# A graph layer and a mixture of experts on one core: picks on the logits with one softmax at the end, normed rows kept with the nodes, the second bias added by VectorE, and scatters of two batches taking turns

### What is the reference?

```python
h   = layernorm(x)
msg = silu(layer_norm(silu([h[ei], h[ej], d2] @ mW1 + mb1)) @ mW2 + mb2)
agg = segment_sum(msg, ei)
x1  = x + h + silu([h, agg] @ uW1 + ub1) @ uW2 + ub2
tok = layernorm(x1)
probs  = softmax(tok @ router_w.T)
rw, re = top_k(probs, 2);  rw = rw / max(rw.sum(), 1e-12)
out = x1 + tok + sum over the two picks e of rw_e * (gelu(tok @ w1[e] + b1[e]) @ w2[e] + b2[e])
```

### Which lines change?

Batches become 2, 3, eight of 5, 3 and 2 blocks. Picks are made on the logits; Exp, the sums and the shares are made once, for all blocks, at the end of `update`. The normed rows are written into `node_rows` itself, whose rows get four more columns for the row numbers, and the scatters read from there. The numbers of the first pick are written once by ACT; ACT rewrites them for the second pick, batch by batch, when the first scatters of that batch have landed. POOL issues the first scatters of a batch in turn with the second scatters of the batch before. POOL makes roots for two blocks at a time. The logits are copied at the head of ACT's step. Expert weights are split every second step. The second bias is loaded into all partitions (1 MB) and added by DVE when it takes the output from PSUM; its matmuls go. The residual is remade in `experts` by ACT from the normed row, the mean and the spread, one block per step. `combine` is joined to `experts`: SP itself waits for the scatters of `y_rows`, then loads. The block that cleared semaphores goes; the clear stands at the head of POOL's stream in `messages`.

```diff
+SIZES = [2, 3] + [BATCH] * 8 + [3, 2]
+BATCHES = [(sum(SIZES[:b]), size) for b, size in enumerate(SIZES)]
...
-            with nc.Block() as block:
-                @block.gpsimd
-                def _(pool):
-                    pool.sem_clear(range(used[0].num, used[-1].num + 1))
...
 def messages(nc, dram, node_rows, ident, kept, used):
         @block.gpsimd
         def _(pool):
+            pool.sem_clear(range(used[0].num, used[-1].num + 1))
...
 def update(...):
         @block.sync
-                    sp.dma_start(b2[:], t["L0_ffn_b2"]).then_inc(biases_in, 16)
+                    sp.dma_start(w["b2"][:], t["L0_ffn_b2"].rearrange("(o e) n -> o e n", o=1).broadcast_to([P, E, D])
+                                 ).then_inc(biases_in, 16)
...
         @block.gpsimd
+            def send_second(b, i):
+                if i == 0:
+                    hold(pool, second_named, b + 1)
+                send(BATCHES[b][0] + i, 1, second_landed)
             for n in range(STEPS):
-                if due(n - 5):
-                    normal(n - 5)
+                if due(n - 6) and n % 2 == 0:
+                    normal(n - 6)
...
                 for b, (s, size) in enumerate(BATCHES):
+                    i = n - (s + size - 1 + SEND)
+                    if not 0 <= i < size:
+                        continue
                     if i == 0:
-                        name_rows(b, 0)
+                        pool.wait_ge(first_named, 1)
                         hold(pool, placed, b + 1)
+                    send(s + i, 0, first_landed[b % 2])
+                    if b:
+                        count = BATCHES[b - 1][1]
+                        for j in range(count):
+                            if j == i - 1 or (i == size - 1 and j >= i):
+                                send_second(b - 1, j)
-                    if i == size:
-                        pool.wait_ge(first_landed[b % 2], landed(b, 2))
-                        name_rows(b, 1)
...
         @block.scalar
             for n in range(STEPS):
+                g = n - 9
+                if due(g):
+                    act.wait_ge(l_ready, g + 1)
+                    nc.scalar.activation(logits[0:BIN, g, :], ps_l[0:BIN, 0:E], ACT.Copy).then_inc(l_kept, 1)
...
-                b = batch_at(n, 10)
-                    act.wait_ge(shifted, b + 1)
-                    nc.scalar.activation(p, p, ACT.Exp).then_inc(exp_ready, 1)
+                b = batch_at(n, SEND + BATCH)
+                if b is not None:
+                    s, size = BATCHES[b]
+                    act.wait_ge(first_landed[b % 2], landed(b, 2))
+                    nc.scalar.activation(node_rows[0:BIN, s:s + size, D:D + 1].bitcast(I32),
+                                         ids[0:BIN, 1, s:s + size].rearrange("p (b o) -> p b o", o=1), ACT.Copy
+                                         ).then_inc(second_named, 1)
...
         @block.vector
-                    nc.vector.tensor_scalar(token[0:BIN, g % HELD, 0:D], x1[0:BIN, q, :], mv[0:BIN, q, 0:1],
-                                            rstd[0:BIN, q, :], ALU.subtract, ALU.mult).then_inc(h2_ready, 1)
+                    nc.vector.tensor_scalar(node_rows[0:BIN, g, 0:D], x1[0:BIN, g % R, :], mv[0:BIN, g, 0:1],
+                                            rstd[0:BIN, g:g + 1], ALU.subtract, ALU.mult).then_inc(h2_ready, 1)
...
-                    nc.vector.tensor_tensor(node_rows[0:BIN, g, :], token[0:BIN, g % HELD, 0:D], x1[0:BIN, g % R, :],
-                                            ALU.add).then_inc(sum_ready, 1)
-                b = batch_at(n, 14)
+                b = batch_at(n, 13)
                     set_places(b)
-                b = batch_at(n, 12)
+                b = batch_at(n, 11)
                     pick(b, 1)
                     count(b)
-                    set_shares(b)
-                b = batch_at(n, 11)
-                    softmax(b)
-                    pick(b, 0)
                 b = batch_at(n, 10)
-                    shift_logits(b)
+                    pick(b, 0)
...
 def experts(...):
         @block.sync
+            for r in range(X):
+                sp.wait_ge(y_sent[r], 32 * len(range(r, T, X)))
+            for n in range(BINS):
+                if n >= F:
+                    sp.wait_ge(second_added, n - F + 1)
+                for k in range(2):
+                    at = k * ROWS + n * BIN
+                    sp.dma_start(y_back[0:rows(n), n % F, k, :], dram["y_rows"][at:at + rows(n), :]
+                                 ).then_inc(y_in[n % F], 16)
...
         @block.scalar
+                if n < BINS:
+                    nc.scalar.activation(node_rows[0:BIN, n, 0:D], node_rows[0:BIN, n, 0:D], ACT.Identity,
+                                         bias=spread["mv"][0:BIN, n, 0:1], scale=spread["gain"][0:BIN, n:n + 1]
+                                         ).then_inc(base_ready, 1)
...
         @block.tensor
-                        pe.matmul(to, w["ones2"][:], w["b2_parts"][:, ds(e, 1), :].rearrange("p o n -> p (o n)"),
-                                  start=True, stop=False)
...
         @block.vector
-                    nc.vector.tensor_copy(y[:, k % Y].rearrange("p i n -> p (i n)"), ps_y[k % 2][:]
+                    nc.vector.tensor_tensor(y[:, k % Y], ps_y[k % 2][:].rearrange("p (i n) -> p i n", i=2),
+                                            w["b2"][:, ds(expert(dve, k), 1), :].broadcast_to([P, 2, D]), ALU.add
                                           ).then_inc(y_kept, 1)
```

More of the change, by code:

```diff
@@ L52 @@
 ROUND = 1.5 * 2 ** 23
+FAR = 3e38
 ROWS = BINS * BIN
@@ L134, in gnn_ffn @@
                 w["b1"] = weights.enter_context(nc.sbuf_tensor("b1", [P, KC, EXPERTS], F32))
[L135 to L139, removed]
+                w["b2"] = weights.enter_context(nc.sbuf_tensor("b2", [P, EXPERTS, D], F32))
+                update(nc, t, dram, node_rows, ident, w, shares, spread, tile_e, tile_off)
+                experts(nc, dram, node_rows, ident, w, shares, spread, tile_e, tile_off, out)
 def nodes_and_sort(nc, t, dram, node_rows, ident, kept):
@@ L1246, in _, with update @@
             pipeline(dve, step, 7, turns=1)
-def update(nc, t, dram, node_rows, ident, w, shares, tile_e, tile_off):
+def update(nc, t, dram, node_rows, ident, w, shares, spread, tile_e, tile_off):
     R, TURNED = 4, 2
@@ L1366, in batch_at @@
             return None
-        def batch_of(g):
-            return [b for b, (s, size) in enumerate(BATCHES) if s <= g < s + size][0]
         def landed(b, n):
@@ L1558, in _ @@
                                          ).then_inc(w_hi_ready, 1)
-                if n == 40:
-                    act.wait_ge(consts, 9)
-                    nc.scalar.activation(w["ones2"][:], ones[0:2, :], ACT.Copy)
+            act.wait_ge(shifted, 1)
+            nc.scalar.activation(prob[0:BIN], prob[0:BIN], ACT.Exp).then_inc(exp_ready, 1)
+            act.wait_ge(lead_ready, 1)
+            nc.scalar.activation(best[0:BIN], best[0:BIN], ACT.Exp).then_inc(exp_ready, 1)
         @block.tensor
@@ L1682, in pick @@
                 if k == 0:
-                    then(nc.vector.scalar_tensor_tensor(out=p, in0=h, scalar=-2.0, in1=p, op0=ALU.mult, op1=ALU.add))
+                    then(nc.vector.scalar_tensor_tensor(out=left[0:BIN, 0:size, :], in0=h, scalar=-FAR, in1=rows,
+                                                        op0=ALU.mult, op1=ALU.add))
             def count(b):
@@ L1700, in count @@
                 add.then_inc(hot_ready, 1)
-            def set_shares(b):
-                s, size = BATCHES[b]
-                tot = total[0:BIN, 0:size]
-                then(nc.vector.tensor_tensor(tot, best[0][0:BIN, 0:size], best[1][0:BIN, 0:size], ALU.add))
-                then(nc.vector.tensor_scalar(tot, tot, 1e-12, None, ALU.max))
-                then(nc.vector.reciprocal(low[0:BIN, 0:size], tot))
-                for k in range(2):
-                    sh = nc.vector.tensor_tensor(shares[0:BIN, k, s:s + size], best[k][0:BIN, 0:size],
-                                                 low[0:BIN, 0:size], ALU.mult)
-                then(sh)
             def set_places(b):
@@ L1862, in experts, with rows @@
         y_kept = sem("y_kept")
+        y_in = [sem(f"y_in{r}") for r in range(F)]
+        base_ready = sem("base_ready")
+        first_added = sem("first_added")
+        second_added = sem("second_added")
+        stored = sem("stored")
         y_sent = [sem(f"y_sent{r}") for r in range(X)]
         block = ctx.enter_context(nc.Block())
+        def rows(n):
+            return BIN if n < BINS - 1 else LAST
         def due(k):
@@ L1890, in _ @@
                         y[:, k % Y, i, :], None).then_inc(y_sent[k % X], 16)
-            for r in range(X):
-                pool.wait_ge(y_sent[r], 32 * len(range(r, T, X)))
         @block.scalar
```

279 lines of the change are left out of this document (118 added, 161 removed).

### What did one profiled run look like?

How to read it: one execution, slowest core, us unless ns; L and a number is a source line. 1 busy time by engine, 2 the same in 40 slices (tenths; PEclk the granted TensorE clock), 3 DMA queues, 4 the chain that set the end, 5 groups by cost and what they waited for, 6 DMA issues and landing times. The chain is left out here.

```text
span 2776.3 us, 63585 instructions
## 1 busy us (share of the span) xinstructions
PE 2101.6 (76%) x14268; PEld 1900.3 (68%) x14269; DVE 2131.2 (77%) x6895; ACT 1683.1 (61%) x3780; POOL 1775.9 (64%) x2320
## 2 busy tenths in 40 slices
PE   0000793039999999999999999999999788369980
PEld 0000682029999999999999999999998566258870
DVE  9993572229999999999999999999997477535546
ACT  5430120128888888888888888888886354145540
POOL 0007777568878878788788787887885256624440
PEclk9999996559999999999999999999999888679995
DMA  4000352012222222222222222222222533334428
GB/s 155 0 1 10 95 145 59 10 55 74 74 71 73 72 71 72 72 72 72 72 72 72 72 72 72 72 72 72 72 72 49 165 106 116 110 96 127 123 96 277
DMA packets 146161, 229.56 MB, mean 83 GB/s; under 512 B 33939, under 2 KB 102213, under 8 KB 145936
## 3 DMA queue, kind: packets, MB, share of 16 engines
q0 software_dynamic: 60672, 139.93, 17.3%
q1 hardware_dynamic: 76352, 80.66, 9.6%
q10 hardware_dynamic: 9040, 7.85, 0.9%
HBM read 166.37 MB, written 61.73 MB: 82 GB/s over the span
## 5 line engine op out<-in xcount | busy, mean ns | idle before, releaser
L1039 POOL DMA_INDIRECT rows<-b_rows,dst_row x838 | 840.0, 1002 | 231.9 <-issue 145.0
L1166 PE MATMUL ps_z<-w_hi,t_hi 128*128 128x256 f32 x1676 | 547.6, 327 | 0.0
L1167 PE MATMUL ps_z<-w_lo,t_hi 128*128 128x256 f32 x1676 | 468.5, 280 | 0.0
L1153 PE MATMUL ps_agg<-rows,onehot 128*126 128x256 f32 x1676 | 455.0, 394 | 17.5 <-DVE node_rows L1188 14.6
L1168 PE MATMUL ps_z<-w_hi,t_lo 128*128 128x256 f32 x1676 | 468.2, 279 | 0.0
L1072 ACT ACTIVATE rows<-rows,shift,rstd_m 128x256 f32<-128x256 f32 x838 | 452.5, 587 | 0.3 <-DVE shift L1196 0.3
L1188 DVE TENSOR_TENSOR node_rows<-node_rows,ps_agg 126x256 f32 x838 | 345.2, 412 | 106.2 <-issue 89.5
L466 POOL DMA_INDIRECT sorted_edges<-pay,place x245 | 242.9, 991 | 279.0 <-DVE place L808 199.4
L1099 ACT ACTIVATE rows<-rows 128x512 f32<-128x512 f32 x419 | 265.0, 633 | 189.1 <-DVE rows L1244 184.2
L1153 PEld LDWEIGHTS ps_agg<-rows,onehot 128*126 128x126 f32 x1676 | 281.5, 188 | 73.8 <-DVE node_rows L1188 23.0
L1049 POOL TENSOR_TENSOR rstd_m<-mv_m,half_m 128x2 f32<-128x2 f32 x419 | 305.8, 730 | 34.9
(11 more groups left out here) (315 smaller groups left out, 4503.4 us busy)
## 6 DMA issues: line engine op xcount, KB each, us to landing
x_e<-by_expert SPq DMA_DIRECT2D x56, 260.0 KB, 2.9
rows<-b_rows,dst_row POOLq DMA_INDIRECT x838
y_f<-y_rows SPq DMA_DIRECT2D x98, 126.0 KB
b_rows<-b_out SPq DMA_DIRECT2D x50, 126.0 KB
u_rows<-u_out SPq DMA_DIRECT2D x50, 126.0 KB
xh_rows<-xh_out SPq DMA_DIRECT2D x50, 126.0 KB
u_row_up<-u_rows SPq DMA_DIRECT2D x50, 126.0 KB
xh_row_up<-xh_rows SPq DMA_DIRECT2D x50, 126.0 KB
```

The costliest lines, as they stand in the source:

```text
L1039: nc.gpsimd.indirect_dma_start(rows[r][:, i, :], None, dram["b_rows"], bass.IndirectOffsetOnAxis(ap=dst_row[:, r, i:i + 1], axis=0)).then_ ...
L1153: mm = pe.matmul(ps_agg[0:BIN, i * D:(i + 1) * D], onehot[:, q, i, 0:BIN], rows[q][:, i, :], start=True, stop=True)
L1166: pe.matmul(z, t_hi[:, k, i, c, :], w2_hi[:, c, :], start=(c == 0), stop=False)
L1167: pe.matmul(z, t_hi[:, k, i, c, :], w2_lo[:, c, :], start=False, stop=False)
```

### What were the times without the change?

| what | value |
|---|---|
| median of 3 runs | 2775.14 us (2773.34 to 2776.78) |
| the profiled execution's own time | 2778.06 us |
| its span, first to last instruction | 2776.3 us |
| busy: PE, DVE, POOL, ACT | 76%, 77%, 64%, 61% of the span |
| granted TensorE clock, mean | 0.93 of full speed |
| DMA over the span | 229.56 MB, 83 GB/s |

### Faster or slower?

The edit saved 3.6% of the run time.

The changed kernel takes 2676.19 us (median of 4 runs, 2669.16 to 2677.72), the kernel before in the same session 2775.96 (2773.34 to 2777.49): ratio 0.9637, 95% interval 0.9618 to 0.9655. The profiled execution took 2676.01 us with a span of 2674.3, against 2778.06 and 2776.3.

What follows compares the result with a forecast made beforehand. The prediction took `update` to be held by PE's waits and POOL's scatters, `experts` by PE, the last stage by DMA. Terms summing to -105 from 2778.06 gave 2673, less 2.9 to the median 2670; range 2650 to 2704.

Steps and rivals of the forecast that it cites:

- the drain: End of `update`, last addition to last scatter: 67.7 us becomes 57.8, -10 (-15 to 0).
- the bias matmuls: In `experts`, dropping them takes a tile from 4.28 to 3.28 us: -51 over 51 tiles (41 to 56).
- the steps from 20 on: Blocks 20 to 49 of `update`: 97.2 us against 127.2, -30.0 (bounds -34 and -14).
- The clearing block, the load, `combine`: Clearing block gone -1.1, its clear moved to `messages` +0.3; 1 MB bias load +3.0; last stage starting without POOL's drain -9.2.
- Steps 4 to 20: Blocks 4 to 20 of `update`, 60.8 us for 16 steps: -7 (0 to -10).
- DVE, ACT, POOL: all below 3.28: In `experts`, the other engines' work per tile stays below PE's 3.28 us, ACT's by 0.3.
- the one with another engine in `experts`: Rival, chance 0.08: DVE reads the expert's number before its addition, POOL waits; tile 3.7 us, saving 30, time 2691.
- a sign of being wrong: A tile over 3.7 us, additions still 4 us apart, or ACT waiting over 3 us per batch for scatters.
- POOL's pace: Steps 20 to 49 of `update`: POOL needs 16.7 us per five steps, 3.35 a step, a little slower than PE.
- The hand-over: Rival, chance 0.20: ACT's wait for landings paces `update`; nine batches take 2 us more each, +18, time 2691.
- without POOL's lag: Best bound for the drain of `update`: -15 instead of -10, POOL not starting its batch 2 us late.
- the eight holds: POOL's waits among the drain's 35 scatters in `update`: eight at 0.4 us, 3.2 of the 50.9 us.

Runs made afterwards that it cites:

- The ten operations: Ten more small VectorE operations ahead of each batch's first pick, added to the changed kernel: 2702.55 us.
- single roots: The changed kernel with GpSimd's roots made for one block at a time instead of two: 2681.71 us.
- the later renaming: The changed kernel with ScalarE's renaming one step later: ratio 0.963.
- the pair of kernels that avoid this: Changed kernel with 12 x-row buffers, picks to scatters one step earlier, renaming one step later from third batch; second also epsilon on VectorE: 2656.48 and 2657.17 us.

### Why was the prediction right, point by point?

**Direction and sum.** -102 us of span against -105, and 2676 us against 2670. The sum is nearer than its terms: the drain gave 5 us more than its term and the bias load cost 2 less, while the bias matmuls gave 7 less, the steps from 20 on 2 less, and two ramps of `experts` cost 1 each. That these errors nearly cancel is luck.

**The clearing block, the load, `combine`.** -0.7 and -9.6 as predicted. GpSimd's drain is still there (12.41 us from 2603.7), but SP's loads begin at 2608.41 without it. The load cost less than the +3.0: VectorE's wait at block 4 went from 10.63 to 12.51 us, inside the bounds of 0 to 6. From SP's first load to block 4 all kernels with the 1 MB take 27.1 to 28.8 us, the two without it 26.2 and 27.3, so its cost is some 1 us and hardly more than the scatter.

**Steps 4 to 20.** -7.9 against -7, which was a share of 12 us and not worked out. The ten operations alone put 8.2 back there.

**The bias matmuls.** The term was right in its mechanism: a tile went from 4.28 to 3.28 us, and without the late loads the stretch is 54.2 us shorter. Alone they were worth 45.2. The Trainium skill (TensorE: Matmul & The Clock Gate, "LDWEIGHTS (loading the stationary operand)") says that the number of rows does not matter for a weight load; for the load itself this trace agrees, 0.18 us for two rows and 0.19 for 128. The prediction took from it that the whole pair would cost what any pair costs (-12, its estimate), and that step does not follow: the time lies in the spacing around the pair. Whether the change of rows or something else at the head of a half makes it, no run tells. The step that failed is "DVE, ACT, POOL: all below 3.28": it went through the engines and left out SP's queue, whose loads depend on a ring of eight tiles. No rival named it; the one with another engine in `experts` had the place, but the tile itself stayed at 3.28, and it was every fourth or fifth tile that a late load made longer. Eleven of the first 51 tiles took over 3.7 us, which the prediction had named as a sign of being wrong; in this part it was wrong.

**Steps 20 to 49.** 99.3 us against 97.2, but the reason given, "POOL's pace", was only half of it. In these steps ten VectorE operations per batch put 13.9 us back, single roots 6.0, the order of scatters 3.7, the place of the logits' copy 1.2, which is read as nothing. The prediction held that VectorE's batch work overran a step by under a microsecond; in fact the ten operations counted in full (2.1 to 2.4 us for ten, 20.8 us in the nine batches between block 4 and block 49, where the additions came 22.2 later).

One thing that the change takes away was put back by no run. Before, ScalarE's Exp and its next silu each come behind a load of an activation table, twice per batch, 12 of them in steps 20 to 49 (15.4 us of ScalarE). Behind the second one silu, the logits' copy and the matrix engine are late:

```profile
2253.20 1.28 ACT L1539 ACT_TABLE_LOAD   x1
...
2255.12 0.58 PE L1574 MATMUL ps_l<-rw_up,h_t_up 128*126 128x8 f32 x4 [0.79 <-ACT logits_up L1547]
```

After, no such load stands in the steps, since Exp is made once at the end. How much of the 27.9 us this is worth, and how much VectorE's residual sum (0.41 us per step), is open; the prediction had no term for the table loads. Part of the gain goes through the clock. Both kernels from 2240 to 2332, before first:

```profile
2240.00:2332.00 92.00, 73.54 (x376) 57.06 (x376) 69.66 (x269) 46.31 (x127) 57.20 (x87) 0.89 0.37 111
```

```profile
2240.00:2332.00 92.00, 81.66 (x505) 68.42 (x506) 71.32 (x275) 45.79 (x152) 66.82 (x80) 1.00 0.50 146
```

Before, the matrix engine paused 2.33 to 2.49 us at the logits once per batch, and its products behind the pause took some 1.9 us for four instead of 1.03. After, no such slow products occur between 2202 and the last addition. With the ten operations they are back (clock 0.93 in the same stretch). The prediction had no term for this.

**The hand-over.** The rival with 0.20 was there in small: ScalarE waited 1.0 to 2.6 us in each of the last five batches that fall into the steps, where 1.1 was worked out and under 2 was named as the sign of being right. The longest one in the profiled execution:

```profile
2303.10 0.21 ACT L1539 ACTIVATE node_rows<-ids_up 126x5 int32<-126x5 f32 x1 [2.56 <-DMA by_expert<-node_rows,place_up]
...
2304.57 0.41 PE L1559 MATMUL ps_st<-ident,act_up 126*128 126x126 f32 x2 [2.14 <-ACT act_t_up L1516]
```

That step took 5.10 us. Taken as 0, the hand-over cost the steps some 4 us (99.3 against 95.1 with the later renaming). At the end only 1.8 of that showed, because the later renaming made GpSimd wait once; in the pair of kernels that avoid this the hand-over cost 8.1.

**The drain.** -15.1, the bound "without POOL's lag". Behind the last addition POOL issued 39 scatters, the first 0.3 us later, 1.38 apart on average: 52.3. The first scatter of the batch of blocks 35 to 39, and the only one behind it with a gap clearly over 0.30:

```profile
2339.01 1.16 POOL L1454 DMA_INDIRECT by_expert<-node_rows,place_up  x1 [0.23 <-issue]
...
2369.17 0.98 POOL L1454 DMA_INDIRECT by_expert<-node_rows,place_up  x1 [0.69 <-issue]
```

That batch begins 6.8 us behind the last addition, where 8 was taken, and its 35 scatters take 45.8 us to the start of the last, where 49.9 was. The step that was mis-sized is the eight holds of 0.4 us beyond the ordinary gap, 3.2 in sum: one gap of 0.69 is all that shows, 0.4 in sum.

### What carries over to other kernels?

When a tile gets shorter, go through every ring that feeds or empties it, the DMA queues' too: a buffer's round trip does not shrink as the tiles do (here by 6 us, while eight tiles shrank by 8), and that took back 10.6 of 54.2 us. An engine's idle share says little about a burst of small operations on it: if the matrix engine waits for what stands behind the burst, each operation counts, and the pause may cost the clock as well. Where two chains run at nearly the same pace, adding to each alone and to both tells them apart, but read in the trace by which waits each addition reaches the end: the run with the scatters in the order of before came out at a theory's number by another way.

### What was not expected of the hardware?

A pause of the matrix engine of 2.20 us was followed by 5.5 us at a granted clock of 0.50 in one kernel, and one of 2.14 us by none in another (its four products behind it take 1.03 us, the clock of 2305 to 2310 is 1.00). So the two pauses near 2.2 us cost very differently, and a step of 7.83 instead of 5.10 came from a wait that was nearly the same. What decides between them no run tells.
